# All eight x tiles ahead of the second weight block, and VectorE without the normalising

### Which function is being tuned?

```python
def reference(x, weight, bias, kk, aa):          # x: 1 x 8192 x 4096, weight: 4096 x 4096
    h = layernorm(x)
    q = transpose(h, (2, 0, 1))                  # batch of one: softmax over one entry is 1
    prob = softmax(einsum('lnc,lmc->lnm', q, q) / c ** 0.5)
    x = x + (h + transpose(einsum('lnm,lmc->lnc', prob, q), (1, 2, 0)))
    w_b = aa * tanh(kk * weight)
    return x + einsum('bsi,oi->bso', layernorm(x), w_b) + bias
```

### Which lines change?

All eight x tiles stand in the arrival list ahead of weight piece 16, the first of block 1. Tiles 5, 6 and 7 make their block 0 products one after the other, with the transposes of the next tile between them, before block 1 begins; two groups are evicted ahead of the last tile's statistics instead of five and six ahead of tiles 6 and 7. ScalarE and GpSimd normalise two chunks each of every tile, and VectorE none. The number of weight pieces whose tanh stands ahead of each tile is listed in TANH_BEFORE.

```diff
@@ -38,15 +38,15 @@
 
 
 ARRIVAL = [("x", 0), ("w", 1), ("x", 1), ("w", 3), ("x", 2), ("w", 3), ("x", 3), ("w", 3),
-           ("x", 4), ("w", 3), ("b", 2), ("r", 4), ("x", 5), ("w", 8), ("x", 6), ("w", 6), ("x", 7)]
+           ("x", 4), ("w", 3), ("x", 5), ("w", 3), ("b", 2), ("r", 4), ("x", 6), ("x", 7)]
+
+TANH_BEFORE = [1, 4, 7, 10, 13, 16, 16, 20]
 
 JOIN = [0, 3, 6, 9, 12, 15]
 
+EVICTED = 2
+
 EARLY = 5
-JOIN6 = 4
-
-EVICTED = {6: 5, 7: 6}
-JOIN7 = 9
 
 
 def tensor_order():
@@ -64,20 +64,26 @@
         todo.extend(filler[4:])
         todo.extend(("U", t, 0, q) for q in ready)
 
+    def products(t, between):
+
+        for q in range(PPB):
+            if between is not None and q in (9, 10, 12, 14):
+                todo.append(("T", between, (9, 10, 12, 14).index(q)))
+            todo.append(("U", t, 0, q))
+
     for p in range(PPB):
         filler = [("U", t, 0, p) for t in joined]
         if p in JOIN:
             t = len(joined)
-            join(t, range(p + 1), filler)
+            join(t, range(p + 1) if t < 5 else [], filler)
             joined.append(t)
         else:
             todo += filler
+    products(5, 6)
+    products(6, 7)
+    products(7, None)
     for p in range(PPB):
-        filler = [("U", t, 1, p) for t in range(EARLY)]
-        if p in (JOIN6, JOIN7):
-            join(6 if p == JOIN6 else 7, range(PPB), filler)
-        else:
-            todo += filler
+        todo += [("U", t, 1, p) for t in range(EARLY)]
     for ot in range(1, NO):
         for t in range(EARLY if ot == 1 else 0, NT):
             todo += [("U", t, ot, p) for p in range(PPB)]
@@ -165,7 +171,7 @@
 
     norm_of, norm_count = {}, {}
     for t in range(NT):
-        for c, e in enumerate("ADPP" if t < 6 else "ADAD"):
+        for c, e in enumerate("APAP"):
             norm_of[t, c] = e, sum(1 for v in norm_of.values() if v[0] == e) + 1
 
     def wait_normalized(eng, t, c):
@@ -248,9 +254,8 @@
             gpsimd.dma_start(rb[i % NRB][:, :],
                              x_h[t * 128:(t + 1) * 128, ot * 512:(ot + 1) * 512]).then_inc(s_rb[i % NRB], 16)
 
-        for t in range(6):
-            normalize(t)
-        for i in range(NG):
+        def serve(i):
+
             t, ot = closed[i]
             gpsimd.wait_ge(s_ev, i + 1)
             if i < NG - NT:
@@ -261,6 +266,14 @@
             for o in range(2, NO):
                 if last_of[o - 2] == i:
                     load_bias(o)
+
+        for t in range(NT - 1):
+            normalize(t)
+        for i in range(EVICTED):
+            serve(i)
+        normalize(NT - 1)
+        for i in range(EVICTED, NG):
+            serve(i)
 
     @block.vector
     def _(vector):
@@ -340,18 +353,18 @@
             vector.scalar_tensor_tensor(o[:, :], acc[bank_of[t, ot]][:, :], b1a[:, t:t + 1], r[:, :],
                                         ALU.add, ALU.add).then_inc(s_ev, 1)
 
-        vector.wait_ge(s_const, 48)
-        vector.tensor_scalar(aak[:, :], aa[:, :], RS_K, None, ALU.mult)
-        done = 0
-        for t in range(NT):
-            while done < EVICTED.get(t, 0):
-                evict(done)
-                done += 1
+        for t in range(NT - 1):
             statistics(t)
+            if t == 0:
+                vector.wait_ge(s_const, 48)
+                vector.tensor_scalar(aak[:, :], aa[:, :], RS_K, None, ALU.mult)
             coefficients(t)
-        while done < NG:
-            evict(done)
-            done += 1
+        for i in range(EVICTED):
+            evict(i)
+        statistics(NT - 1)
+        coefficients(NT - 1)
+        for i in range(EVICTED, NG):
+            evict(i)
 
     @block.scalar
     def _(scalar):
@@ -383,17 +396,12 @@
         scalar.dma_start(aa[:, :], aa_h[:, :]).then_inc(s_const, 16)
         scalar.wait_ge(s_const, 48)
         w = 0
-        tile = 0
-        for kind, n in ARRIVAL:
-            if kind == "w":
-                for _ in range(n):
-                    tanh_piece(w)
-                    w += 1
-                normalize(tile)
-                evict_transposed(tile)
-                tile += 1
-        normalize(tile)
-        evict_transposed(tile)
+        for t in range(NT):
+            while w < TANH_BEFORE[t]:
+                tanh_piece(w)
+                w += 1
+            normalize(t)
+            evict_transposed(t)
         while w < NO * PPB:
             tanh_piece(w)
             w += 1
```

### Where does the old version spend its time?

How to read it: one execution, slowest core, us unless ns; L and a number is a source line. 1 busy time by engine, 2 the same in 40 slices (tenths; PEclk the granted TensorE clock), 3 DMA queues, 4 the chain that set the end, 5 groups by cost and what they waited for, 6 DMA issues and landing times.

```text
span 537.3 us, 6856 instructions; the slowest of 8 cores (526.7 to 537.3 us)
## 1 busy us (share of the span) xinstructions
PE 477.6 (89%) x2319; PEld 226.4 (42%) x2364; DVE 167.4 (31%) x347; ACT 187.9 (35%) x171; POOL 84.3 (16%) x138
## 2 busy tenths in 40 slices
PE   1568883978999957999999999999999999999996
PEld 1434441524544412444444444444444444444442
DVE  1888843378213311222222222222211112222221
ACT  0478646524464235440445043504350423200000
POOL 0222212300013210111211121111111211110000
PEclk9769897888999986999999999999999999999999
DMA  7999988996169998997699569965897599422211
GB/s 229 287 295 332 298 275 272 326 280 229 39 213 271 317 283 257 274 245 254 163 276 286 220 136 264 298 238 126 274 301 258 124 243 282 152 82 78 79 39 40
DMA packets 35282, 120.02 MB, mean 223 GB/s; under 512 B 5168, under 2 KB 5168, under 8 KB 35248
## 3 DMA queue, kind: packets, MB, share of 16 engines
q1 hardware_dynamic: 25056, 87.57, 51.0%
q0 software_dynamic: 9760, 31.99, 23.3%
q10 hardware_dynamic: 432, 0.03, 0.1%
HBM read 102.79 MB, written 16.78 MB: 223 GB/s over the span
## 4 chain that ended last, share of the span: by engine, by line
PE 66%; DMA 19%; DVE 5%; SPq 4%; ACT 2%; issue 2%; DVEq 1%; POOL 0%; ACTq 0%; POOLq 0%
PE acc L431 65%; DMA wr<-wpieces 13%; DMA h2T<-x 4%; SPq L190 2%; DVE stats L285 2%; DMA rb<-x 2%; ACT wp L363 2%; SPq L196 1%; PE ptr L416 1%; ACT h2b L371 1%; DVEq L286 0%; DVE sc L275 0%; DVE sc L271 0%; DVE outs L340 0%; DVE mv L287 0%
## 5 line engine op out<-in xcount | busy, mean ns | idle before, releaser
L431 PE MATMUL acc<-wp,h2T 128*128 128x512 bf16 x2003 | 453.2, 385 | 18.6 <-ACT wp L363 13.5
L431 PEld LDWEIGHTS acc<-wp,h2T 128*128 128x128 bf16 x2048 | 201.3, 99 | 261.0 <-issue 30.4
L363 ACT ACTIVATE wp<-wr,kk_sb 128x1024 bf16<-128x1024 f32 x128 | 144.2, 1146 | 218.8 <-DMA wr<-wpieces 158.1
L340 DVE SCALAR_TENSOR_TENSOR outs<-acc,b1a,rb 128x512 f32<-128x512 f32 x64 | 48.1, 751 | 314.4 <-PE acc L431 312.3
L257 POOL DMA_DIRECT2D y<-outs x56 | 30.6, 547 | 325.6 <-DVE outs L340 324.5
L332 DVE SCALAR_TENSOR_TENSOR rb<-rb,s1a,bb 128x512 f32<-128x512 f32 x64 | 47.6, 744 | 18.8 <-DMA rb<-x 18.8
L416 PE MATMUL ptr<-ident_sb,h2b 128*128 128x128 bf16 x256 | 23.7, 259 | 24.9 <-ACT h2b L371 24.2
L378 ACT COPY h2T<-ptr 128x1024 bf16<-128x1024 bf16 x32 | 31.0, 1014 | 21.6 <-PE ptr L416 21.6
L248 POOL DMA_DIRECT2D rb<-x x60 | 32.8, 546 | 27.0 <-DVE outs L340 24.9
L416 PEld LDWEIGHTS ptr<-ident_sb,h2b 128*128 128x128 bf16 x256 | 20.5, 118 | 33.4 <-issue 31.6
L285 DVE BATCH_NORM_STATS2 stats<-xs 128x6 f32<-128x512 f32 x48 | 29.3, 678 | 7.0 <-DMA xs<-x 7.0
(11 more groups left out here) (18 smaller groups left out, 29.8 us busy)
## 6 DMA issues: line engine op xcount, KB each, us to landing
wr<-wpieces SPq DMA_DIRECT2D x128, 512.0 KB, 9.7
rb<-x POOLq DMA_DIRECT2D x60, 256.0 KB, 8.8
y<-outs POOLq DMA_DIRECT2D x56, 256.0 KB, 6.8
xs<-x SPq DMA_DIRECT2D x24, 512.0 KB, 12.8
h2T<-x SPq DMA_DIRECT2D x8, 512.0 KB, 17.1
y<-outs SPq DMA_DIRECT2D x8, 256.0 KB, 2.0
bb<-biasrow POOLq DMA_DIRECT2D x6, 256.0 KB, 12.1
rb<-x SPq DMA_DIRECT2D x4, 256.0 KB, 13.3
```

The lines of the kernel that those rows point to most:

```text
L340: vector.scalar_tensor_tensor(o[:, :], acc[bank_of[t, ot]][:, :], b1a[:, t:t + 1], r[:, :], ALU.add, ALU.add).then_inc(s_ev, 1)
L363: scalar.activation(wp[ot % 2][:, p * PW:(p + 1) * PW], wr[w % RING][:, :], AF.Tanh, bias=0.0, scale=kk[:, :]).then_inc(s_wt, 1)
L431: mm = tensor.matmul(acc[bank_of[t, ot]][:, :], h2T[:, t * D + k * 128:t * D + (k + 1) * 128], wp[ot % 2][:, k * 512:(k + 1) * 512], start ...
```

### What were the times without the change?

| | before |
|---|---|
| median of 3 runs | 540.12 us (538.92 to 540.59) |
| the profiled execution | 538.84 us, span of its slowest core 537.3 us |
| TensorE products (acc) | 2048, busy 453.2 us |
| TensorE busy | 477.6 us (89%) |
| VectorE / ScalarE / GpSimd busy | 167.4 / 187.9 / 84.3 us |
| DMA | 120.02 MB, mean 223 GB/s |

### What happened to the run time?

New time over old: 0.9678, so faster.

The kernel after took 522.09 us (median of 4 runs, 519.82 to 525.73) against 539.85 us for the kernel before in the same comparison: a ratio of 0.9678, 95% interval 0.9617 to 0.9739, so about 17.4 us faster. The profiled execution took 519.82 us, and its slowest core has a span of 518.3 us where it was 537.3.

A forecast was written before the change was run, and what follows sets the result against it. TensorE sets the pace once everything is resident: block 0 ends near 118 us (93, about 11, some 13), 1792 products take 386 us, late weights and the end 10; span 514, time about 516 us, range 506 to 530.

The forecast's parts named there:

- The mechanism: Tiles 6 and 7 come late, ScalarE's weight work stands behind them, DMA runs at 0.36 from 130 to 160 us.
- ScalarE's hold: In the old kernel ScalarE's weight work stands behind late tiles 6 and 7; the change removes the DMA hole.
- such a slower end: x 7 waits for tile 5's normalising, TensorE starves, block 0 ends near 145 us: 545 us; chance of slower 0.07.
- Dropping VectorE's normalising is worth little by itself: Taking normalising from VectorE gains little, since two evictions and the arrival now bound tile 7; no size given.
- the end of block 0: Block 0's last products end near 118 us, after which TensorE should stay full.
- 93 us: Time at 289 GB/s to load x (16.8 MB), the first block (8.4 MB) and 1.5 MB of bias and residual.
- 11 us for tile 7's statistics to its first chunk: Tile 7 needs about 11 us from statistics to its first normalised chunk, as tile 6 did before.
- 13 us more: Tile 7's transposes and 32 products take some 13 us after its first normalised chunk.
- the two evictions: On VectorE, two evictions and the arrival were said to bound tile 7; no size given.
- 10 us for late weights at the next block and for the end: Allowance of 10 us on top of block 0 and 386 us for the other 1792 products.

### Why was the prediction right, and where its sum was off?

The forecast was 516 us from 540, faster; the measured median was 522.09 us, 17.4 us gained by the ratio of 0.9678 where 24 were forecast.

- **The mechanism was right.** The forecast held that the late tiles 6 and 7 hold ScalarE's weight work, that the DMA is little used from 130 to 160 us for that reason (a share of 0.36), and that TensorE would stay full once block 0 ended early. After the change that share is 0.93, and on the slowest core TensorE makes 371 products in the 80 us from 120 to 200 us, 0.2156 us each, and does not pause until its last product.

- **The main cause of the gain** is that block 2's weights come in time. Before, tile 7's transposes came only at 143 us, behind block 1's products, and ScalarE stood in that tile until 148.2 us with the tanh of pieces 27 to 31 behind it. Right behind that hold lay a second: the pieces of block 2 overwrite block 0's weights, so the first of them may not be written before block 0's last group is done. TensorE lost 13.1 us between 160 and 220 us, waiting for these pieces (9.2 us) and then making products at the lower level of its clock. With pieces 27 to 31 made ahead of tile 7, block 2's pieces written into other buffers, and nothing else changed in the old kernel, it took 528.93 us, 11.4 us faster than before (0.979, 0.9755 to 0.9825), and the waits at the start of block 2 were gone on all eight cores. That is about two thirds of the 17.4 us. The forecast named ScalarE's hold but not the weight buffer behind it: with pieces 27 to 31 made earlier and the buffers left alone the gain was 2.7 us, with the buffers changed alone nothing (1.0014).

- **The rest**, about 6 us, was lost by the old kernel ahead of 160 us: 27 products, 5.8 us, by then. The same holds between the old kernel with both holds removed and the new one: their profiled executions lie farther apart than their medians (10.2 us of span against 6.8 us), and the whole of it arose ahead of 160 us (47 products, 10.1 us). Which part of the change won this, the x tiles' arrival, VectorE's fewer evictions or TensorE's order, no run isolates.

- **Arrival and order need each other.** With the new arrival order alone in the old kernel the time was 537.33 us (0.9948): TensorE's order still put tile 7's transposes at 144 us. With the new orders and the old arrival it was 555.99 us (1.0298): TensorE waited twice for some 20 us, for tiles 6 and 7. The forecast had described such a slower end, TensorE without work because no products of block 1 fill in; but it saw x 7 waiting for tile 5's normalising, and here x 7 waited for weight pieces ahead of it in the queue.

- **"Dropping VectorE's normalising is worth little by itself" was right.** With it put back, the kernel took 522.1 us, against 522.09 without.

- **The term that was mis-sized is the end of block 0**, forecast at 118 us. It was near 127: 225 products by 120 us leave 31, or 6.7 us. The forecast took 93 us for the bytes, 11 us for tile 7's statistics to its first chunk, and 13 us more. What set tile 7's start was VectorE's chain and not its bytes, though those too came later than 93 us: the last of tile 7's x was issued at 86.4 us and landed by 97.4. The timeline of VectorE after the change (start, length, what):

```profile
90.78 1.29 DVE L298 BATCH_NORM_STATS2 stats<-xs 128x6 f32<-128x512 f32 x2 [0.82 <-DMA xs<-x]
...
97.18 0.21 DVE L325 TENSOR_SCALAR cf<-cf,mv 128x1 f32<-128x1 f32 x1
...
100.09 0.75 DVE L353 SCALAR_TENSOR_TENSOR outs<-acc,b1a,rb 128x512 f32<-128x512 f32 x1
100.76 4.83 DVE L298 BATCH_NORM_STATS2 stats<-xs 128x6 f32<-128x512 f32 x8
```

  Tile 6's last chunk landed at 90.78 us; its coefficients end at 97.4, the two evictions at 100.8, and only then tile 7's statistics start, without waiting for x. They start at 100.8 us and not 93, 7.8 us late, most of the 8.7 us by which block 0 ended later. The forecast named the two evictions, but its sum counted neither them nor tile 6's coefficients. Its 11 us were short as well: they come from a chain of waits that shows seven of tile 6's eight statistics. From the first of them (110.6 us) tile 6 took 11.6 us, and tile 7 took 11.5 after the change.

- **The clock** takes part of what is left, as TensorE's timeline after the change shows:

```profile
112.57 1.01 PE L424 MATMUL ptr<-ident_sb,h2b 128*128 128x128 bf16 x8 [4.68 <-ACT h2b L384]
...
118.86 0.61 PE L424 MATMUL ptr<-ident_sb,h2b 128*128 128x128 bf16 x8
119.31 211.03 PE L439 MATMUL acc<-wp,h2T 128*128 128x512 bf16 x977
```

  After 4.68 us without work eight transposes of tile 7 take 1.01 us, and the last eight 0.61; the granted clock was 0.50 of 2.4 GHz, its lower level, from 112.5 to 117 us, and 1.00 again from 118.5 us on. From the first normalised chunk (112.3 us) to the end of block 0 it was 14.4 us and not 13.

- **The other end of the sum was too large.** The forecast allowed 10 us for late weights at the next block and for the end. The span of 518.3 less 126.7 for block 0 and 386 for 1792 products leaves 5 us, nearly all of it the end: no product waited after 119 us, and the last one ended at 514.0 us. The two errors, 9 us too early and 5 us too much, partly cancel, and that is luck. The profiled execution is the fastest of the four; the median stands 2.3 us above it, which no trace explains.

That products go at 0.2155 us each is what the Trainium skill, page "TensorE: Matmul & The Clock Gate", section "Wait — 56ns, not 53.3ns?", states for products of 512 columns at the full clock: 215.7 ns from start to start. The trace agrees, with 371 in 80 us.

### What carries over to other kernels?

Where an engine serves two streams in one program order, look for what the other stream waits for while it stands, and for how long after that the loss shows: here a tile that joined late at 143 us cost TensorE 13 us near 200. When a wait is taken away and little is gained (2.7 us), look in the trace for the next wait right behind it before dropping the theory; of two holds that end close together, either alone can be worth little (here 2.7 us and nothing) and both together much more (11.4 us). Forecasts of a stage's end should add up the serial work of the engine that makes its coefficients, and not only the bytes.

### What did the runs show of the hardware?

In the profiled execution of the kernel after, TensorE's granted clock was 1.00 on all eight cores from 200 to 480 us, with 1298 weight loads of products on each, 0.2157 us apart. After a stretch without work it was at its lower level: in the kernel after 4.68 us of idling were followed by 0.50 from 112.5 to 117 us, and in the kernel before waits of 2.6, 3.0 and 3.2 us, with two products between each and the next, went with 0.50 from 200 to 209 us.
